# Filling a 24-tile input ring by halves of 12 tiles instead of pieces of 6

## The edit

The twelve pieces of 6 tiles become two of 6 and five of 12 tiles, each of these one half of the ring; the tail of 20 tiles is cut as 8, 6, 3, 2, 1. The transfer of the last tiles' weights still goes behind the last main piece. The order of the tiles, the ring's size and all that the engines compute stay as they are.

```diff
 RING = 24
-PIECE = 6
+HALF = RING // 2
 MAIN = 3 * RING
-TAIL = (5, 4, 3, 3, 2, 1, 1, 1)
-PIECES = (PIECE,) * (MAIN // PIECE) + TAIL
+TAIL = (8, 6, 3, 2, 1)
+PIECES = (HALF // 2,) * 2 + (HALF,) * (MAIN // HALF - 1) + TAIL
 LOOP = MAIN + sum(TAIL)
 UNITS = LOOP // UNIT
-W_LAST_BEHIND = MAIN // PIECE - 1
+W_LAST_BEHIND = MAIN // HALF
```

## The computation

```python
# r_entity_idxs: (1024, 12500) float32 of zeros and ones; W: (128, 12500) float32
entities = jnp.einsum('be,le->bl', entity_idxs, W)
s = jnp.sum(entity_idxs, axis=1)
s_safe = jnp.where(s != 0, s, 1.0)
scale = jnp.where(s != 0, 1.0 / s_safe, 1.0)
return entities * scale[:, None]          # (1024, 128)
```

## Where the time went without the edit

| | us |
|---|---|
| time, median of 3 (lowest to highest) | 146.11 (146.07 to 146.23) |
| the profiled execution's own time / its span | 145.95 / 144.1 |
| TensorE matmul busy | 105.7 (73%) |
| VectorE busy | 97.2 (67%) |
| ScalarE busy | 96.5 (67%) |
| share of the chain that ended last: transfers xw<-loop | 73% |
| share of that chain: TensorE L419 | 10% |
| moved by the transfers | 58.16 MB, mean 404 GB/s |
| issue to landing, pieces of 6 tiles (3456 KB), median | 26.1 |

### Its profile

The page is one execution under the profiler, slowest core; times in us unless marked ns, Lnnn a source line. Parts: engine busy times, 40 slices in busy tenths (PEclk is TensorE's granted clock), DMA queues, the critical chain, the costliest instruction groups (busy, mean ns, idle before and its releaser), DMA issues.

```text
span 144.1 us, 2875 instructions
## 1 busy us (share of the span) xinstructions
PE 105.7 (73%) x785; PEld 99.3 (69%) x785; DVE 97.2 (67%) x242; ACT 96.5 (67%) x71; POOL 4.8 (3%) x15
## 2 busy tenths in 40 slices
PE   0400899959596795959597695959689998889990
PEld 0400998858495785848596684849587987789970
DVE  0304569586574849578474859668479898999993
ACT  3204569596684849577584859668486986699891
POOL 1000000000000000000000000000000000000083
PEclk9999999999999999999999999999999999999997
DMA  7899999999989898989898989898999999999923
GB/s 230 369 392 468 422 438 453 407 468 392 476 384 476 384 484 376 491 369 491 369 491 369 491 369 491 369 491 369 419 435 425 425 425 430 422 403 404 394 76 116
DMA packets 4853, 58.16 MB, mean 404 GB/s; under 512 B 542, under 2 KB 1182, under 8 KB 2674
## 3 DMA queue, kind: packets, MB, share of 16 engines
q1 hardware_dynamic: 4706, 57.93, 95.2%
q10 hardware_dynamic: 144, 0.20, 0.4%
HBM read 57.60 MB, written 0.52 MB: 403 GB/s over the span
## 4 chain that ended last, share of the span: by engine, by line
DMA 73%; PE 10%; DVE 6%; issue 3%; ACT 3%; DVEq 1%; SPq 1%; POOLq 0%; POOL 0%; ACTq 0%
DMA xw<-loop 73%; PE acc L419 10%; ACT x_ring L261 3%; DVE dve_out L311 2%; DVE parts L304 1%; DVE y_sum L370 1%; DVE row_sum L364 1%; DVE parts L306 1%; SPq L201 1%; POOL y L189 0%; POOLq L81 0%; DVE row_sum L367 0%; DVEq L304 0%; SPq L194 0%; DVEq L346 0%
## 5 line engine op out<-in xcount | busy, mean ns | idle before, releaser
L419 PE MATMUL acc<-parts,x_ring 128*128 128x258 f32 (+1 forms) x744 | 100.1, 291 | 34.7 <-ACT x_ring L261 27.4
L419 PEld LDWEIGHTS acc<-parts,x_ring 128*128 128x128 f32 (+1 forms) x744 | 94.2, 194 | 40.4 <-issue 31.6
L261 ACT ACTIVATE x_ring<-xw 128x2048 fp32r x36 | 67.7, 1910 | 36.2 <-POOLq L184 26.6
L311 DVE SCALAR_TENSOR_TENSOR dve_out<-xw 128x1024 bf16 x46 | 56.1, 1220 | 0.0
L304 DVE CAST parts<-xw 128x256 fp32r (+1 forms) x56 | 15.1, 269 | 35.1 <-POOLq L184 26.3
L306 DVE TENSOR_TENSOR parts<-xw,parts 128x256 fp32r<-128x256 f32 (+1 forms) x56 | 21.2, 378 | 4.7 <-DVE parts L304 0.3
L270 ACT ACTIVATE x_ring<-xw 128x1024 fp32r x20 | 19.5, 1047 | 4.6 <-POOLq L184 4.6
L189 POOL TENSOR_SCALAR y<-y_sum,row_sum 128x128 f32<-128x128 f32 x7 | 4.4, 642 | 136.3 <-DVE row_sum L367 136.3
L284 ACT ACTIVATE x_last<-x_final 128x640 fp32r<-128x640 f32 (+2 forms) x9 | 5.5, 673 | 0.5 <-DMA x_final<-ends 0.4
L419 PE MATMUL acc<-parts_last,x_last 128*128 128x258 f32 x40 | 5.5, 291 | 0.0
L419 PEld LDWEIGHTS acc<-parts_last,x_last 128*128 128x128 f32 x40 | 5.0, 189 | 0.4 <-ACT x_last L284 0.2
(11 more groups left out here) (17 smaller groups left out, 3.6 us busy)
## 6 DMA issues: line engine op xcount, KB each, us to landing
xw<-loop SPq DMA_DIRECT2D x12, 3456.0 KB, 26.1
xw<-loop SPq DMA_DIRECT2D x2, 1728.0 KB, 27.2
xw<-loop SPq DMA_DIRECT2D x1, 2880.0 KB, 25.7
xw<-loop SPq DMA_DIRECT2D x1, 2304.0 KB, 25.5
xw<-loop SPq DMA_DIRECT2D x3, 576.0 KB, 26.8
x_final<-ends SPq DMA_DIRECT2D x5, 320.0 KB, 22.9
xw<-loop SPq DMA_DIRECT2D x1, 1152.0 KB, 26.7
x_final<-ends SPq DMA_DIRECT2D x1, 640.0 KB, 27.9
```

Source lines behind the costliest of these rows:

```text
L261: nc.scalar.activation(x_ring[:, slot(s):slot(s) + UNIT, :], xw[:, bass.ds(at, UNIT), 0:B], ACT.Copy).then_inc(x_ready, UNIT)
L311: return nc.vector.scalar_tensor_tensor(tiles(dve_out[0:rows, buf, 0:n * f // 2], n), low(words[:, :, 0:f // 2]), 0.0, low(words[:, :, f / ...
L419: return nc.tensor.matmul(acc[:, b, 0:N], x, parts, start=first, stop=last)
```

## Expected

Input transfers were taken to bound the kernel where the change acts, at an unchanged rate; coarser landing at the end added 5.5 us, giving 151.6, and a quarter of the possible clock loss made it 152.1 us, range 150.4 to 155.0.

## Measured

The edit cost 6.5% of the run time.

The changed kernel takes 156.3 us (median of 6, 154.48 to 157.17) against 146.13 us of the kernel before beside it: a ratio of 1.0646, 95% interval 1.0585 to 1.0708, so 6.5% slower and outside the forecast range. Medians take in all runs, while ratios compare fast runs alone (of the changed kernel four of six, 155.5 us on average). The profiled execution took 155.07 us with a span of 153.3 us, 9.2 us more than the span before.

The account below looks back on a forecast made before the run.

Parts of the forecast that it names:

- backlog behind coarse landings: End of main part: tiles 60 to 71 arrive together, so closing matmuls start at 140.2 instead of 134.7, +5.5 us.
- should just keep the transfers running: Ring refills: a half is used up 13.2 us after landing, another lands every 16.4 us, so refills queue 3.2 us ahead.
- The clock: TensorE after pauses: up to 2 us lost, with later refills and small transfer stalls giving 154 us; a quarter counted.
- The strongest way to the other side: Transfers: longer rows 4% faster, last half 4 us earlier, closing work 1.5 us less: 146.1 us; faster 0.01, same 0.01.

## Looking back

### Why the prediction failed on the size, with the direction right

The change makes the kernel 6.5% slower (156.3 against 146.13 us), outside the range that was forecast (150.4 to 155.0, likeliest 152.1). In the profiled executions the span grows by 9.2 us, and the start of the closing matmuls moves by 9.3 us, from 134.69 to 144.00.

**The main cause, foreseen: backlog behind coarse landings, 5.0 us.** The engines are given the last 12 tiles of the main part only when all 12 have landed. Then 32 loop tiles are left, and TensorE needs 1.08 us for each, against 1.37 us in the transfers. TensorE cannot begin before the whole half is there and cannot catch up after. With the clock up, two kernels with halves of 12 tiles (one with matmuls of zeros in the pauses, one that issued its refills by 6 tiles) took 36.6 us from ScalarE's begin on the last half to the closing matmuls; before it was 31.65 from its begin on the last 6 tiles. The forecast had 5.5. Two runs with the same transfers of 6 tiles, issued only when a whole half was free, isolate coarse landing with all that it brings: where the engines got each 6 tiles as they landed the ratio to the kernel before was 1.0219, where they got 12 together it was 1.0642: 4.2%, or 6.2 us. Nearly all of the 1.0219 is the coarser tail: the kernel before with that tail alone had 1.0192. This does not come on top of the 5.0: behind the last coarse half TensorE no longer waits for the tail (0.30 us at most).

**The step that failed: the refill is queued "about 3.2 us before the other half has landed", and that "should just keep the transfers running".** The forecast had a half used up 13.2 us after landing and took the lead that this leaves as enough; late landing had no term in its main sum. In the trace a half was used up after 14.5 to 14.6 us, as TensorE was slow behind each pause. That leaves a lead of 1.8 us before the half ahead has landed whole. The next two times the lead was 3.1 and 3.5 us only because that half was late itself. Before the first of the 16 transfer engines was done with the half ahead, the leads were 1.2, 2.0 and 0.8 us. At the first, all engines stood short of work for 0.7 to 1.3 us, and at the third 15 of them for about 1 us; after the second, one engine alone fell 1.7 us behind the other 15. The last half landed 2.8 us late: 2.1 us on 15 engines, 0.7 us more on that one.

With each half filled by two transfers of 6 tiles, each issued when its own places were free, the half landed on time, and the kernel took 152.48 us (ratio 1.0449). With those two transfers issued only when the whole half was free the loss was back: 155.82 us (1.0642). So it is when the refill is issued, and the 55 KB rows have no part in it. In the kernels with whole-half refills, lead before the first engine's end and loss of this engine add up to 1.8 to 2.0 us wherever the lead was 1.6 us or less.

The Trainium skill, "DMA: Bandwidth & Descriptors", gives in "Anatomy of one DMA — SWDGE (gpsimd) path" a fixed cost of about 2.0 us per transfer beside the movement itself, for transfers that GpSimd issues. SyncE issues these, and the trace agrees in size: 1.2 us of lead went with 0.7 us of loss, 0.8 with 1.1, and 2.0 with 0.1. That it is the same cost is not shown.

**The clock was under-counted.** The prediction named it, with refills that come later for it and small transfer stalls, and counted a quarter of 2 us. In fact TensorE ran slowly behind each pause before a half. Three windows of the changed kernel (columns: window, length, busy and matmuls, granted clock, share of the DMA engines, GB/s):

```profile
71.40:73.60 2.20, 0.00 (x0) 1.00 0.88 377
73.60:78.00 4.40, 4.34 (x24) 0.61 0.93 402
78.00:88.00 10.00, 9.84 (x75) 1.00 1.09 442
```

TensorE stood still for 3.29 us, to 73.66. In the next 4.4 us the granted clock was 0.61, so it was mostly at 1.2 GHz, and then at 2.4 GHz again. Behind the last half this lies on the path and cost 1.5 us (38.1 against 36.6 us). With matmuls of zeros in the pauses the mean granted clock rose from 0.92 to 0.985 and the kernel took 153.15 us, ratio 1.0488 instead of 1.0646, some 2.3 us less; in the profiled executions 1.5 us of it was saved on the last half's first units and 0.65 us by its earlier landing. The clock also sets the lead of the refill: in that run a half was used up 13.0 us after landing where the clock stayed up, and 14.5 us where it fell. It fell there once, so the run does not show what the lateness is without any fall; its last half was still 2.2 us late, of which 1.3 us arose, on one transfer engine, while the clock was up.

The Trainium skill, "TensorE: Matmul & The Clock Gate", says in "What's actually happening" that "the default state is throttled, and activity releases the throttle". The windows above agree: 0.61 in the first 4.4 us of work behind the pause, 1.00 after.

The sum is 5.0 of backlog, 2.8 of late landing and 1.5 of clock, 9.3 us, where the forecast had 5.5, none and 0.5. The strongest way to the other side, a transfer faster by 4% through longer rows, did not come: an undisturbed half took 16.34 us, two pieces of 6 tiles 16.42 us, and long and short rows gave the same time.

What stays open is why one of the 16 transfer engines fell behind the others: by 1.7 us in the changed kernel and 1.3 us with matmuls of zeros, where its half had been issued 2.0 and 2.7 us before the first engine ran out. With refills by 6 tiles the engines stayed within 0.5 us of each other. No run varied the lead alone.

### What to carry to other kernels

Where the engines are only a little faster than the transfers (1.08 against 1.37 us a tile here), a late large piece sets the end: add to each landing the start of the pipeline and the time of all tiles that are then left, and take the latest sum. Landing and refill are separate sizes: with 6 tiles landing at a time, refilling whole halves cost at most some 0.4 us; with 12 landing at a time the same refill rule cost 2.8 us. For the lead of a refill look at the transfer engine that is done first, not at the landing of the whole: 0.8 and 1.2 us before its end were too little here, 2.0 us was enough for it. And coarse landing makes the pauses of the compute engines longer, which has a price of its own when TensorE's clock falls in them.

### What the hardware showed that was not expected

- Short pauses were enough to bring TensorE down to 1.2 GHz, but not each time. Behind pauses of 1.94, 2.20, 3.29 and 3.61 us in the changed kernel the next matmuls were slow (48 in 7.51 us behind the first). One of 2.10 us in another kernel left it up (32 in 4.05 us). The kernel before, with 1.56 to 1.74 us between its pieces, had a mean granted clock of 0.994; with the new tail alone one pause of 1.76 us was followed by 48 matmuls in 7.50 us.
- A transfer that was queued 1.8 us before the one ahead of it had landed came 17.6 us behind it instead of 16.3. One that was queued 3.5 us before found 15 of the 16 engines done 1.7 us early, and they lost 1 us; the engine that was last lost nothing.
- In the kernel before the granted clock is listed as 1.00 from 12 to 20 us, while 48 matmuls from 14.79 on take 8.14 us, 0.170 us each, against 0.127 later. There the durations tell the speed.
